# Four chunks of a round weighed by ScalarE in the four-head attention passes, and ScalarE's share moved behind the next column one-hots

**Profile.** One profiled execution on the slowest core, in us unless ns is written; L12 is line 12 of the kernel. 1 busy time (PEld: TensorE's weight loads), 2 busy tenths in 40 slices (PEclk: granted clock), 3 DMA queues, 4 the chain that ended last, 5 costly groups with the idle time before them and its releaser, 6 DMA issues. The chain is left out here.

```text
span 6260.4 us, 90240 instructions
## 1 busy us (share of the span) xinstructions
PE 4736.7 (76%) x24003; PEld 3605.3 (58%) x24003; DVE 3874.4 (62%) x9169; ACT 3549.3 (57%) x8843; POOL 3736.9 (60%) x3964
## 2 busy tenths in 40 slices
PE   4656577767776777668887997888997888897776
PEld 3555444445554555456665885666885666773443
DVE  7322333347776677768998448998447998663333
ACT  2444343335554555467775666776676776556554
POOL 0777677757772777337775327776226776116775
PEclk6555566667777777788988998888998898997665
DMA  1111233344552555347776227776227778224334
GB/s 56 63 57 57 88 104 105 105 105 132 134 134 66 135 133 133 74 157 235 237 234 171 63 72 235 234 233 186 62 69 223 231 235 210 83 88 128 104 104 101
DMA packets 392038, 841.12 MB, mean 134 GB/s; under 512 B 92953, under 2 KB 203451, under 8 KB 388163
## 3 DMA queue, kind: packets, MB, share of 16 engines
q0 software_dynamic: 209680, 603.03, 34.6%
q1 hardware_dynamic: 173696, 228.71, 11.3%
q10 hardware_dynamic: 8243, 4.30, 0.2%
HBM read 727.80 MB, written 107.96 MB: 134 GB/s over the span
## 5 line engine op out<-in xcount | busy, mean ns | idle before, releaser
L700 POOL DMA_INDIRECT ring<-tab_kv,idx_i x1392 | 1324.0, 951 | 476.5 <-issue 395.3
L1122 PE MATMUL pp<-ring,oh 128*128 128x256 f32 x1760 | 801.3, 606 | 298.1 <-DMA ring<-tab_h,idx_i 115.3
L700 POOL DMA_INDIRECT ring<-tab_z,src_i x880 | 838.0, 952 | 285.5 <-issue 253.5
L769 PE MATMUL pp<-ring,X 128*128 128x264 f32 x2784 | 825.7, 442 | 102.3 <-DVE ring L930 81.6
L1122 PEld LDWEIGHTS pp<-ring,oh 128*128 128x128 f32 x1760 | 466.3, 291 | 633.1 <-issue 329.3
L1256 DVE TENSOR_TENSOR acc<-acc,pp 128x256 f32 x880 | 370.4, 421 | 730.2 <-PE pp L1122 660.3
L938 DVE TENSOR_TENSOR acc<-acc,pp 128x264 f32 x1576 | 671.3, 426 | 234.2 <-PE pp L769 144.3
L726 PE MATMUL pq<-Qs,oht 128*128 x6816 | 709.4, 245 | 73.9 <-ACT oht L800 54.4
L726 PEld LDWEIGHTS pq<-Qs,oht 128*128 128x128 bf16 x6816 | 572.9, 104 | 267.4 <-issue 113.0
L930 DVE TENSOR_TENSOR ring<-ring,pc 128x1024 f32<-128x1024 f32 (+1 forms) x568 | 644.1, 1135 | 132.1 <-PE pc L746 132.1
L769 PEld LDWEIGHTS pp<-ring,X 128*128 128x128 f32 x2784 | 559.3, 214 | 243.8 <-DVE ring L930 88.5
(11 more groups left out here) (357 smaller groups left out, 8816.4 us busy)
## 6 DMA issues: line engine op xcount, KB each, us to landing
oht<-lo_row_p SPq DMA_DIRECT2D x174, 256.0 KB
tab_kv<-X SPq DMA_DIRECT2D x100, 384.0 KB
oht<-lo_row_s SPq DMA_DIRECT2D x110, 256.0 KB, 3.6
drow<-in_dst SPq DMA_DIRECT2D x25, 1024.0 KB
tab_h<-hs SPq DMA_DIRECT2D x25, 1024.0 KB, 4.4
ring<-tab_kv,idx_i POOLq DMA_INDIRECT x1392
tab_kv<-room SPq DMA_DIRECT2D x50, 384.0 KB, 3.0
ring<-tab_z,src_i POOLq DMA_INDIRECT x880
```

Source lines behind the costliest of these rows:

```text
L700: nc.gpsimd.indirect_dma_start(out=ring[:, w % RW, c, :], out_offset=None, in_=table, in_offset=bass.IndirectOffsetOnAxis(ap=idx[:, w * WC ...
L769: last = nc.tensor.matmul(pp[n % NB][:, 0:W8], oh[:, w % 2, UC * n + c, :], ring[:, w % RW, UC * n + c, 0:W8], start=(c == 0), stop=(c == ...
L1122: last = nc.tensor.matmul(bank[:, c * D:(c + 1) * D], oh[:, b, 2 * k + c, :], ring[:, b, k, c, :], start=True, stop=True)
```

**Starting point.**

| what | before |
|---|---|
| time, median of 3 runs (lowest to highest) | 6257.97 us (6249.37 to 6261.31) |
| profiled execution: its own time, span | 6262.11 us, 6260.4 us |
| busy: PE, DVE, ACT, POOL | 76%, 62%, 57%, 60% |
| mean granted TensorE clock | 0.776 |
| L700 POOL gathers of the four-head passes | x880, busy 838.0 us |
| L930 DVE weighing, all passes | x568, busy 644.1 us |
| L834 ACT weighing, eight-head passes | x1392, median 305 ns |

**Computes.**

```python
# four heads, twice
z = (x @ W).reshape(n, 4, 64)
e = leaky_relu(el[src] + er[dst], 0.2)
ex = exp(e - segment_max(e, dst)[dst])
out = segment_sum(z[src] * (ex / segment_sum(ex, dst)[dst])[:, :, None], dst)
# eight heads, three times
scores = sum(Q[dst] * typed(K[src]), axis=-1) / sqrt(32) * mu[edge_type]
w = exp(scores - segment_max(scores, dst)[dst]);  w = w / segment_sum(w, dst)[dst]
agg = segment_sum(V[src] * w[..., None], dst)
```

**Change tried.** With four heads the last four chunks of a full round (12 to 15) are multiplied by ScalarE, head by head, 16 instructions of 128 x 64; VectorE keeps three of its four multiplications. The last, half round is VectorE's alone. ScalarE's share of round w now stands in round w + 1, behind the first `columns` made there (`columns(2 * w + 4)`, the first half of round w + 2) and ahead of both `rows` and the second `columns`; in the eight-head passes, where the share stays two chunks, it moves there too. The aggregations of those chunks wait for ScalarE's semaphore `s_mp`.

```diff
--- before.py
+++ after.py
@@ -644,7 +644,9 @@
         RW, LOB = 2 if dots else 4, 3
         NQ, UC = WC // 4, 2 if lay.pair else 1
         NU, NB = WC // UC, 2 if dots else 4
-        QU, HU = NU // NQ, NU // 2
+        QU, HU, NM = NU // NQ, NU // 2, NQ if dots else NQ - 1
+        own = WC - (2 if dots else 4)
+        mine_of = lambda w: WC if quads(w) < NQ else own
         quads = lambda w: NQ if lay.pair or w < nw - 1 else NQ // 2
         units = lambda p: range(p * NU // 8, (p + 1) * NU // 8)
         with stage() as s:
@@ -760,10 +762,11 @@
                             e.wait_ge(s_oh, 2 * w + n // HU + 1)
                         if n == 0:
                             e.wait_ge(s_ex, w + 1)
-                        if dots and n == NU - 1:
-                            e.wait_ge(s_mp, w + 1)
+                        if UC * n >= mine_of(w):
+                            if UC * n == own:
+                                e.wait_ge(s_mp, w + 1)
                         elif n % QU == 0:
-                            e.wait_ge(s_m, w * NQ + n // QU + 1)
+                            e.wait_ge(s_m, w * NM + n // QU + 1)
                         e.wait_ge(s_acc, w * NU + n + 1)
                         for c in range(UC):
                             last = nc.tensor.matmul(pp[n % NB][:, 0:W8], oh[:, w % 2, UC * n + c, :], ring[:, w % RW, UC * n + c, 0:W8],
@@ -810,11 +813,22 @@
                         half = oh[:, w % 2, 8 * h:8 * h + 8, :]
                         nc.scalar.activation(half, half, ACT.Relu, scale=-1.0, bias=1.0).then_inc(s_oh, 1)
 
+                    def own_share(w):
+                        if quads(w) == NQ:
+                            e.wait_ge(s_ex, w + 1)
+                            for c in range(own, WC):
+                                for h in range(heads):
+                                    v = ring[:, w % RW, c, h * D // heads:(h + 1) * D // heads]
+                                    last = nc.scalar.activation(v, v, ACT.Copy, scale=ring[:, w % RW, c, D + h:D + h + 1])
+                            last.then_inc(s_mp, 1)
+
                     columns(0)
                     columns(1)
                     for w in range(nw):
                         if w + 1 < nw:
                             columns(2 * w + 2)
+                        if w:
+                            own_share(w - 1)
                         rows(w, 0)
                         if quads(w) == NQ:
                             rows(w, 1)
@@ -826,13 +840,7 @@
                         nc.scalar.activation(gr[:, :], ratio_row, ACT.Exp).then_inc(s_eg, 1)
                         e.wait_ge(s_T5, w + 1)
                         nc.scalar.copy(ring[:, w % RW, :, D:W8], ex_t.rearrange("p (h c) -> p c h", h=HD)).then_inc(s_ex, 1)
-                        if dots:
-                            e.wait_ge(s_ex, w + 1)
-                            for c in (WC - 2, WC - 1):
-                                for h in range(HD):
-                                    v = ring[:, w % RW, c, h * HW:(h + 1) * HW]
-                                    last = nc.scalar.activation(v, v, ACT.Copy, scale=ring[:, w % RW, c, D + h:D + h + 1])
-                            last.then_inc(s_mp, 1)
+                    own_share(nw - 1)
 
                 @blk.vector
                 def _(e):
@@ -924,7 +932,7 @@
                     def weigh(w, q):
                         if q == 0:
                             e.wait_ge(s_T4, w + 1)
-                        c1 = 4 * q + (2 if dots and q == NQ - 1 else 4)
+                        c1 = min(4 * q + 4, mine_of(w))
                         v = ring[:, w % RW, 4 * q:c1, 0:D].rearrange("p c (h x) -> p c h x", h=heads)
                         ex = sc_t.rearrange("p (h c) -> p c h", h=HD)[:, 4 * q:c1, 0:heads]
                         nc.vector.tensor_tensor(v, v, bc(ex, 3, D // heads), ALU.mult).then_inc(s_m, 1)
@@ -956,7 +964,7 @@
                             elif w and kind == "t":
                                 tl = tiles(w - 1)
                                 rescale(w - 1, tl)
-                            elif w and kind == "W":
+                            elif w and kind == "W" and 4 * p < own:
                                 weigh(w - 1, p)
                             elif w and kind == "A":
                                 for n in units(p):
```

**Effect.** The kernel now needs 1.8% more time.

The changed kernel takes 6372.62 us (median of 8 runs, 6364.74 to 6379.73) against 6262.12 us for the kernel before in its 8 runs: ratio 1.0179, 95% interval 1.0168 to 1.019. It is slower by 110 us; the forecast was 6310 us, in a range that ended at 6340 us.

A forecast was written before the change was run, and what follows sets the result against it. The prediction took the four-head compute loop, 21.3 us a round against the gathers' 20.1 us, as the bound. About 1.0 us more over 54 rounds, +54 us, and 0 us for the eight-head passes gave 6310 us, range 6235 to 6340.

The forecast's parts named there:

- The saving on VectorE: Four-head passes: one 1.21 us weighing per full round leaves VectorE, worth up to 1.2 us a round, about 60 us.
- ScalarE's added time: Four-head rounds: 16 scalings of 64 columns on ScalarE, 0.25 us each, 4.0 us in all.
- The slack: Four-head rounds: second column one-hots end 2.9 us before TensorE starts on them, so 4.0 us more makes them 1.1 us late.
- The failed step: Four-head rounds: the whole chain behind the late one-hots moves, VectorE's 1.2 us become waiting, a round grows about 1.0 us.
- The forecast of nothing for the eight-head passes: Eight-head passes: ScalarE's share only changes places with the column one-hots, about 2.2 us, used last in the round: 0 us.
- The rival that the kernel would end at 6200 us: Four-head passes: second column product has more slack, loop keeps 1.2 us and runs at the gathers' 20.1 us; faster: chance 0.18.

**Why the prediction had the side right and the size wrong.**

**The main cause.** ScalarE makes the second half of the next round's column one-hots, and TensorE needs them for a product ahead of the last aggregations of the round (`N2`, ahead of `G7`). ScalarE's 16 scalings stand in its queue ahead of these one-hots, and the one-hots now set the round of the four-head passes. With the same 16 scalings sent to a spare tile and all weighing given back to VectorE, the kernel still took 6375.63 us, against 6372.62 us for the change and 6268.72 us for the kernel before in the same comparison.

**The saving on VectorE was real, and never reached the end.** The prediction gave it up to 1.2 us a round, cut by the gathers at 20.1 us. With nobody weighing those chunks the kernel took 6209.08 us and a round 20.30 us. In the changed kernel VectorE spends it waiting: its wait for aggregations in the second four-head pass went from 47.5 to 130.4 us.

**ScalarE's added time was right.** The estimate was 4.0 us for 16 scalings of 64 columns; one round shows 3.91 us, and the one-hots end 3.87 us later in the mean of 22 rounds.

**The slack was read too large.** The prediction took 2.9 us from one round between the end of the one-hots and TensorE's start on them. Over 22 rounds this lay between 1.70 and 3.69 us, 2.47 us in the mean, and after the change 0.13 us are left, so 2.34 us were used up. The shift beyond it is 3.87 - 2.34 = 1.53 us, where 1.1 us were forecast.

**The failed step: that the chain behind the late one-hots would only move.** The prediction carried it over unchanged and took a growth of about 1.0 us a round. In fact that chain also became 1.08 us longer: 0.70 us in the 12 small matmuls of the product itself, 0.20 us from there to the last scans and 0.18 us from the scans to the exponential. With the 1.53 us that makes the measured growth, 2.60 us a round.

The largest of the three is register work. The 12 matmuls take their tile from a register. While TensorE was busy with the aggregations ahead of them, these operations ran ahead unseen (13 of them from 1524.8 to 1526.4 us, the first weight load at 1526.44); once the queue stands at the semaphore of the one-hots, they are done between the weight loads. With the tile fixed in the program the loads went out in 0.4 instead of 1.5 us and the kernel fell to 6302.56 us. It is not the clock: with filler matmuls in the idle time the granted clock was 1.00 instead of 0.50 and the product took 1.48 us to the next aggregation, as without them (1.50). Put together, the end of the one-hots and the last aggregation were 2.47 + 0.81 = 3.28 us apart before, and after the change, with nothing but the product between them, 0.13 + 1.50 = 1.63 us; with the fixed tile it is 0.05 + 0.33 = 0.38 us.

The other two go with TensorE's clock. From the product to the scans a round took 2.61 us at a granted clock of 0.50, which 40 of 44 rounds had after the change, and with filler 1.85 us at 1.00; before the change it was 2.40 us at 1.00 and 2.48 us at 0.50. From the scans to the exponential it took 2.74 us at 1.00 and 3.25 us at 0.50; 10 of 44 rounds had the full clock there before, none after. The filler kept the clock up behind the product in only part of the rounds, and that kernel took 6362.41 us; what a clock kept up in all of them would give was not measured.

**The rest.** Over the two passes the rounds come to 114.9 us more, in a span that grew by 109.9 us; the eight-head passes took 0.9 us more and the other stages 5.9 us less, within the spread of the runs. The forecast of nothing for the eight-head passes held: moving ScalarE's share there, alone, gave 6269.6 us, ratio 1.0004. The rival that the kernel would end at 6200 us had the slack large enough for all four chunks; even two chunks used it up and ended where the kernel was before (6262.47 us).

**What to carry to other kernels.**

Work moved to an idle engine costs what it pushes back in that engine's queue: compare its length with the distance from the end of the work behind it to its user, over many rounds and not in one. In this kernel a queue that had run ahead hid work (register operations) that came back in full once it had to stand at a semaphore, after a wait of 0.15 us as after one of 2.55 us, so price the user's first instructions as they run after a wait. An engine's idle time in a round says nothing on whether it can take a share at that place: ScalarE waited 9.18 us ahead of the exponential in the round read before the change and could not take 3.9 us earlier in its queue.

**What the runs showed of the hardware.**

Twelve matmuls of 8 columns with a register address each took 1.5 us after a wait at a semaphore of only 0.15 us, as much as after one of 2.55 us, and about 0.5 us when their queue had run ahead; with a fixed address they took 0.4 us after a wait of 2.46 us. Their length did not follow the clock: 1.44 us to the next aggregation at a granted clock of 1.00, 1.49 us at 0.50, both in the changed kernel.

In the round shown TensorE's granted clock was 1.00 before the new idle time and 0.50 when it worked on after 2.55 us without work; in 7 of 44 rounds it was still at 1.00 through the whole product after that idle time, and fell behind it. With filler it was at 1.00 through the product in 40 of 44 rounds, and behind it in only 15. The Trainium skill, TensorE: Matmul & The Clock Gate, section What's actually happening, has the same two levels, 1.2 GHz by default and 2.4 GHz when the array has been busy. The aggregation matmuls (128 x 264, f32) took 386 ns each at 1.00 and 647 ns at 0.50.
